# An adder convolution: TensorE sums x by columns for the group norm, features become 16 rows of 512, and one feature per chunk moves to ScalarE

## The diff under test

In the loop, ScalarE's sum pass over x falls away. Instead TensorE takes each 128x128 block of x as weights and multiplies it with one column of constants, 32 blocks accumulated in one PSUM column (`sum_cols`); VectorE copies the column, and TensorE adds it over the partitions. The deviation term of the mean falls away too: the squares are now taken about the mean over all partitions. Features are written as 16 rows of 512 columns (8192), each tap reading x from its own column, where before they were one run of 8224 columns and TensorE picked the tap's columns. In the 55 preparing chunks the split of features goes from 224 D and 64 A to 223 D and 65 A; the 9 late chunks keep 219 and 69. The step tables and the strings are set anew.

```diff
-        feat_d = sb("feat_d", [P, D_SLOTS, FEAT], BF16)
-        feat_a = sb("feat_a", [P, A_SLOTS, FEAT], BF16)
+        feat_d = sb("feat_d", [P, D_SLOTS, ROWS * W], BF16)
+        feat_a = sb("feat_a", [P, A_SLOTS, ROWS * W], BF16)
...
+        def taken(source, tap):
+            kh, kw = tap // 3, tap % 3
+            return xt[:, bass.ds(source + kh * QP, FEAT)].rearrange("p (r c) -> p r c", c=QP)[:, :, kw:kw + W]
+        def feature(feat, slot):
+            return feat[:, slot, :].rearrange("p (r c) -> p r c", c=W)
...
-        EVICT_AT = 9
+        EVICT_AT = 8
-        MEAN_STEPS = (79, 86, 114, 121)
-        COPY_STEPS = (85, 91, 119, 126)
+        MEAN_STEPS = (52, 71, 113, 124)
+        COPY_STEPS = (56, 75, 122, 127)
-        BLUR_STEPS = (1, 3, 5, 7, 10, 11, 13, 16, 18, 19, 21, 24, 25, 27, 28, 31, 35, 37, 39, 40, 45, 45, 47, 48, 52, 53, 55, 57, 59, 61,
-            64, 67, 70, 73, 74, 75, 78, 79, 80, 82, 85, 87, 89, 91, 92, 94, 96, 98)
+        BLUR_STEPS = (1, 1, 4, 5, 6, 9, 15, 17, 20, 20, 25, 26, 27, 29, 32, 34, 42, 43, 44, 49, 49, 52, 53, 54, 59, 63, 64, 65, 65, 68,
+            68, 68, 69, 77, 79, 80, 81, 83, 84, 87, 89, 89, 91, 91, 98, 100, 101, 104)
-        X_SUM_STEP = 71
-        X_SQUARE_STEP = 75
+        COL_STEPS = (12, 14, 14, 14, 14, 15, 16, 17, 18, 20, 21, 23, 27, 27, 28, 30, 33, 34, 34, 37, 38, 39, 41, 41, 42, 42, 42, 45, 46,
+            47, 47, 48)
+        COLS_COPY_STEP = 52
+        REFLECT_STEP = 48
+        X_SQUARE_STEP = 68
...
-                if step == X_SUM_STEP:
+                if step == REFLECT_STEP:
                     reflect(g + 1, 1 - p)
-                    x_sum(g + 1, 1 - p)
...
-                        nc.scalar.activation(feat_a[:, slot, :], xt[:, bass.ds(source + (tap // 3) * QP, FEAT)], ACT.Relu,
+                        nc.scalar.activation(feature(feat_a, slot), taken(source, tap), ACT.Relu,
...
+            def copy_cols(g):
+                dve.wait_ge(cols_summed, g - AHEAD)
+                nc.vector.tensor_scalar(x_cols[:, :], scal[:, 4:5], -float(P) / GROUP_N, None, ALU.mult).then_inc(cols_copied, 1)
...
-                        nc.vector.tensor_scalar(feat_d[:, slot, :], xt[:, bass.ds(source + (tap // 3) * QP, FEAT)],
+                        nc.vector.tensor_scalar(feature(feat_d, slot), taken(source, tap),
...
+            def sum_cols(g, p, n):
+                i, c = n // (W // P), n % (W // P) * P
+                if n == 0:
+                    pe.wait_ge(x_loaded, 16 * (g - AHEAD) + 16)
+                ins = nc.tensor.matmul(scal[:, 4:5], rows_of[p][:, i, 2 + c:2 + c + P], mean_m[:, 0:1], start=(n == 0), stop=(n == COL_PARTS - 1),
+                                       skip_group_check=True)
+                if n == COL_PARTS - 1:
+                    ins.then_inc(cols_summed, 1)
+            def loop_x_mean(g, n):
+                if n == 0:
+                    pe.wait_ge(cols_copied, g - AHEAD)
+                    pe.wait_ge(copied2, 2 * g - 2)
+                    nc.tensor.matmul(scal[:, 0:1], mean_m, x_cols[:, :], start=True, stop=True).then_inc(sum1, 1)
+                else:
+                    pe.wait_ge(x_seen, g + 1)
+                    nc.tensor.matmul(scal[:, 1:2], mean_sq_m, x_stats[:, 1:2], start=True, stop=True).then_inc(sum1, 1)
...
-                            at = ((SETS * j + s) * RPB + r) * QP + kw
+                            at = ((SETS * j + s) * RPB + r) * W
```

More of the change, by code:

```diff
@@ L42 @@
 PREP_MAKERS = (
[L43 to L50, removed]
+    "DDADDDDADDDADDDDDDADDDDADADDADDDDDDA",
+    "DDADDADDDDDDDADADDDADDADDDDDDADDDDDA",
+    "DDDADDDADDADDDDDDADDDDDADADADDDDADDD",
+    "ADDDDADDDDDDDAADDDDDDDAADDDADDDDDDDA",
+    "DADDDADDDADDDDADDDDADADDDDADDDDADDDA",
+    "DDDDDDADADDDDADDADDDDDDAADDDDDADDDDA",
+    "DDDDADDDADDDDADADDDDADDADDDDDADDDDAD",
+    "DADDDDDDADDDDDDADDADDDADDDDADADDDDAD",
 )
 LATE_MAKERS = (
-    "DDDADDDADDDADDDDADDDADDDDADDDADDDADD",
-    "DADDDADDDADDDDADDDADDDADDDADDDADDDAD",
+    "DDDADDDADDDDADDDADDDADDDDADDDADDDADD",
+    "DADDDADDDDADDDADDDADDDADDDADDDADDDAD",
     "DDADDDADDDDADDDADDDADDDADDDADDDDADDD",
     "ADDDADDDADDDADDDDADDDADDDADDDADDDADD",
-    "DADDDADDDADDDDADDDADDDADDDADDDADDDAD",
+    "DADDDADDDDADDDADDDADDDADDDADDDADDDAD",
     "DDDADDDADDDADDDADDDADDDDADDDADDDADDD",
@@ L74 @@
 PAIRS = TILES // 2
+COL_PARTS = TILES * (W // P)
 def home(g):
@@ L241, in build @@
         spread = sb("spread", [P, 4], F32)
+        x_cols = sb("x_cols", [P, 1], F32)
         coef1 = sb("coef1", [P, 2, 3], F32)
@@ L301, in build @@
         wide_step, wide_ready = sem("wide_step"), sem("wide_ready")
+        cols_summed, cols_copied = sem("cols_summed"), sem("cols_copied")
         x_seen, x1_seen, act_step = sem("x_seen"), sem("x1_seen"), sem("act_step")
@@ L312, in build @@
         setup_v, setup_t, neg_ready = sem("setup_v"), sem("setup_t"), sem("neg_ready")
+        def taken(source, tap):
[3 more added lines that the diff above has]
+            return feat[:, slot, :].rearrange("p (r c) -> p r c", c=W)
         block = ctx.enter_context(nc.Block())
         FINISH_AT = 0
-        EVICT_AT = 9
-        S_STEPS = (106, 111, 115, 118, 122, 126, 130, 134, 138)
-        S_HI_STEP = 11
-        S_TAKE_STEP = 10
+        EVICT_AT = 8
+        S_STEPS = (112, 113, 115, 120, 121, 123, 131, 134, 139)
+        S_HI_STEP = 8
+        S_TAKE_STEP = 7
         S_LO_STEP = 13
-        MEAN_STEPS = (79, 86, 114, 121)
-        COPY_STEPS = (85, 91, 119, 126)
+        MEAN_STEPS = (52, 71, 113, 124)
+        COPY_STEPS = (56, 75, 122, 127)
         CENTRE_STEP = 133
-        BLUR_STEPS = (1, 3, 5, 7, 10, 11, 13, 16, 18, 19, 21, 24, 25, 27, 28, 31, 35, 37, 39, 40, 45, 45, 47, 48, 52, 53, 55, 57, 59, 61,
-            64, 67, 70, 73, 74, 75, 78, 79, 80, 82, 85, 87, 89, 91, 92, 94, 96, 98)
-        X1_STEPS = (17, 43, 55, 82, 95, 106)
-        QUANTISE_STEP = 138
-        CLIP_STEP = 140
-        X_SUM_STEP = 71
-        X_SQUARE_STEP = 75
+        BLUR_STEPS = (1, 1, 4, 5, 6, 9, 15, 17, 20, 20, 25, 26, 27, 29, 32, 34, 42, 43, 44, 49, 49, 52, 53, 54, 59, 63, 64, 65, 65, 68,
+            68, 68, 69, 77, 79, 80, 81, 83, 84, 87, 89, 89, 91, 91, 98, 100, 101, 104)
+        X1_STEPS = (26, 50, 63, 85, 95, 111)
+        QUANTISE_STEP = 136
+        CLIP_STEP = 139
+        COL_STEPS = (12, 14, 14, 14, 14, 15, 16, 17, 18, 20, 21, 23, 27, 27, 28, 30, 33, 34, 34, 37, 38, 39, 41, 41, 42, 42, 42, 45, 46,
[3 more added lines that the diff above has]
+        X_SQUARE_STEP = 68
         X1_SQUARE_STEP = 113
@@ L512, in _, with loop_first_coefs @@
             coefs_x1 = [two(scale2, moment[:, 4:5], neg_half[:, :], ALU.pow), two(shift2, moment[:, 3:4], scale2, ALU.mult)]
+            def loop_first_coefs(g, p, at):
+                wait_counted(pool, copied1, 2 * g + 2)
+                chain(at, coefs_x(p), coefs1_ready)
             def first_coefs(g, p, at):
@@ L535, in _ @@
                     g = 2 * pair + p
-                    first_coefs(g + 1, 1 - p, 5 * g + 3)
-                    second_coefs(g, 5 * g + 6)
+                    loop_first_coefs(g + 1, 1 - p, 4 * g + (3 + AHEAD))
+                    second_coefs(g, 4 * g + (5 + AHEAD))
         @block.scalar
@@ L568, in x_sum @@
             def x_sum(g, p):
-                if isinstance(g, int) and g < AHEAD:
+                if g < AHEAD:
                     act.wait_ge(x_early_loaded[p], 16 * (g // EARLY_HOMES) + 16)
@@ L572, in x_sum @@
                     act.wait_ge(x_loaded, 16 * (g - AHEAD) + 16)
-                if not isinstance(g, int):
-                    act.wait_ge(q_stored, 32 * (g - 1))
-                elif g:
+                if g:
                     act.wait_ge(x_seen, g)
@@ L582, in x_square @@
             def x_square(g, p):
-                act.wait_ge(act_step, 1 if isinstance(g, int) and g == 0 else 2 * g)
-                nc.scalar.activation(junk(g), rows_of[p][:, :, 2:2 + W], ACT.Square, bias=x_stats[:, 0:1],
+                if isinstance(g, int):
+                    act.wait_ge(act_step, 2 * g if g else 1)
+                else:
+                    act.wait_ge(copied1, 2 * g + 1)
+                    act.wait_ge(q_stored, 32 * (g - 1))
+                mean = x_stats[:, 0:1] if isinstance(g, int) else moment[:, 0:1]
+                nc.scalar.activation(junk(g), rows_of[p][:, :, 2:2 + W], ACT.Square, bias=mean,
                                      accum_out=x_stats[:, 1:2]).then_inc(x_seen, 1)
@@ L591, in x1_square @@
                                      accum_out=x1_stats[:, 0:1]).then_inc(act_step, 1)
-                act.wait_ge(act_step, 2 * g + 3)
+                act.wait_ge(act_step, 2 * g + 3 if isinstance(g, int) else g + (AHEAD + 2))
                 if isinstance(g, int):
@@ L831, in prep_step @@
             def prep_step(g, p, step):
+                if step == COLS_COPY_STEP:
+                    copy_cols(g + 1)
                 if step in COPY_STEPS:
@@ L985, in sum_feature @@
```

(10 more changed lines are left out.)

## The computation

```python
def per_out(wk):                     # one output channel: 32 channels x 9 taps
    return -jnp.sum(jnp.abs(pr - wk[None, :, None]), axis=1)
...
x = x + blur5x5(_gn(x))
x = x + adder3x3(quantise(_gn(x)), quantise(weight)) * INPUT_SCALE
```

## The kernel as it stood

| | before |
|---|---|
| profiled execution | 33743.52 us |
| span of the trace | 33741.7 us |
| VectorE (DVE) busy | 33076.8 us, 98% |
| ScalarE (ACT) busy | 32565.7 us, 97% |
| TensorE (PE) busy | 27322.9 us, 81% |
| GpSimd (POOL) busy | 3035.5 us, 9% |
| TensorE clock granted, mean | 0.945 of full |

### Its profile

One profiled execution on the slowest core, in us unless ns is written; L12 is line 12 of the kernel. 1 busy time (PEld: TensorE's weight loads), 2 busy tenths in 40 slices (PEclk: granted clock), 3 DMA queues, 4 the chain that ended last, 5 costly groups with the idle time before them and its releaser, 6 DMA issues.

```text
span 33741.7 us, 745266 instructions
## 1 busy us (share of the span) xinstructions
PE 27322.9 (81%) x319724; PEld 9858.5 (29%) x320300; DVE 33076.8 (98%) x15360; ACT 32565.7 (97%) x7918; POOL 3035.5 (9%) x1161
## 2 busy tenths in 40 slices
PE   8888888888888888888888888888888888766666
PEld 2222222222222222222322222223222222222222
DVE  5999999999999999999999999999999999999999
ACT  5999999999999999999999999999999999999999
POOL 2110000101000011011000000100010001000000
PEclk8999999999999999999999999999999999999899
DMA  4111111111111111111111111111111111111110
GB/s 134 40 45 47 40 43 44 45 43 40 49 43 41 43 46 43 42 40 49 43 40 43 46 43 43 40 49 43 40 45 44 43 43 40 43 23 22 23 25 17
DMA packets 706863, 1447.61 MB, mean 43 GB/s; under 512 B 152852, under 2 KB 284436, under 8 KB 695376
## 3 DMA queue, kind: packets, MB, share of 16 engines
q1 hardware_dynamic: 703568, 1398.62, 16.4%
HBM read 694.31 MB, written 672.14 MB: 40 GB/s over the span
## 4 chain that ended last, share of the span: by engine, by line
DVE 43%; issue 39%; PE 10%; ACT 6%; POOL 2%; DVEq 0%; ACTq 0%; DMA 0%; SPq 0%; POOLq 0%; PEld 0%
DVE feat_d L852 42%; ACT feat_a L672 6%; PE sums L991 6%; PE blurred L908 2%; POOL coef L498 1%; POOL spread L498 1%; PE blurred L912 1%; PE sums L927 0%; PE sums L928 0%; ACT res L609 0%; PE sums L934 0%; DVE q_int L771 0%; DVEq L851 0%; PE sums L1002 0%; PE blurred L927 0%
## 5 line engine op out<-in xcount | busy, mean ns | idle before, releaser
L852 DVE TENSOR_SCALAR feat_d<-xt,qw 128x8224 bf16 x14291 | 32527.3, 2354 | 244.6 <-PE sums L991 239.9
L672 ACT ACTIVATE feat_a<-xt,neg_qw 128x8224 bf16 (+1 forms) x4141 | 29365.1, 7155 | 701.4 <-PE sums L991 690.4
L991 PE MATMUL sums<-feat_d,sel 128*32 128x512 bf16 x228656 | 15600.7, 402 | 3842.0 <-DVE feat_d L852 3735.0
L991 PEld LDWEIGHTS sums<-feat_d,sel 128*32 128x32 bf16 x228656 | 5479.6, 100 | 14610.6 <-DVE feat_d L852 8574.3
L991 PE MATMUL sums<-feat_a,sel 128*32 128x512 bf16 x66256 | 4804.7, 414 | 1971.5 <-ACT feat_a L672 1967.5
L908 PE MATMUL blurred<-xin,kept 128*128 128x512 f32 x7040 | 3952.1, 643 | 0.0
L991 PEld LDWEIGHTS sums<-feat_a,sel 128*32 128x32 bf16 x66256 | 1658.2, 102 | 5002.2 <-ACT feat_a L672 2653.7
L498 POOL TENSOR_TENSOR spread<-x_stats,moment 128x1 f32<-128x1 f32 x257 | 779.1, 3031 | 24431.5 <-DVE moment L754 19893.4
L908 PEld LDWEIGHTS blurred<-xin,kept 128*128 128x128 f32 x7040 | 1062.3, 188 | 1523.4 <-issue 1486.9
L498 POOL TENSOR_TENSOR coef<-moment,neg_half 128x1 f32<-128x1 f32 x257 | 1259.6, 4901 | 1626.0 <-DVE moment L756 841.3
L912 PE MATMUL blurred<-halo,kept 20*128 20x512 f32 x1760 | 1022.4, 661 | 0.0
(11 more groups left out here) (115 smaller groups left out, 4252.0 us busy)
## 6 DMA issues: line engine op xcount, KB each, us to landing
res<-x_scratch SPq DMA_DIRECT2D x4096, 64.0 KB, 2.1
out<-res SPq DMA_DIRECT2D x4096, 64.0 KB, 1.9
xin<-x SPq DMA_DIRECT2D x122, 2048.0 KB, 9.4
x_scratch<-xin SPq DMA_DIRECT2D x120, 2048.0 KB, 7.5
xt<-q_scratch SPq DMA_DIRECT2D x256, 578.2 KB, 9.4
q_scratch<-q_int SPq DMA_DIRECT2D x256, 514.0 KB, 8.9
halo<-xin SPq DMA_DIRECT2D x2310, 12.0 KB
xt<-x SPq DMA_DIRECT2D x8, 2048.0 KB, 9.4
```

The source lines that it names most:

```text
L672: nc.scalar.activation(feat_a[:, slot, :], xt[:, bass.ds(source + (tap // 3) * QP, FEAT)], ACT.Relu, bias=neg_qw[:, (u * FU + f) * TAPS + ...
L852: nc.vector.tensor_scalar(feat_d[:, slot, :], xt[:, bass.ds(source + (tap // 3) * QP, FEAT)], qw[:, (u * FU + f) * TAPS + tap:(u * FU + f) ...
L991: ins = nc.tensor.matmul(sums[32 * j:32 * j + 32, u % 2, r * W:(r + 1) * W], sel[:, s * (FU + 1) + f, :], feat[:, slot, at:at + W], start= ...
```

## Forecast, written ahead of the run

VectorE was taken to set the loop's pace, ScalarE close behind. Saving 225 us gave 33,497 us; giving back about 1 us a chunk for TensorE waits gave 33,545 us, 0.5% faster, range 33,430 to 33,720 us.

## Measured

Run time went down by 1.1%.

The changed kernel took 33367.32 us (median of 4 runs, 33362.9 to 33372.69) against 33730.24 us before: a ratio of 0.9894, with a 95% interval of 0.9879 to 0.9908. That is 363 us less, 1.1%.

The account below looks back on a forecast made before the run.

Parts of the forecast that it names:

- this sum: VectorE's saved work: 55 loop chunks at 3.8 us plus nine late chunks at 1.8 us, 225 us in all.
- 8 ns a feature for the narrower rows: On VectorE, the 32 columns that fall away save about 8 ns on each of 223 features a chunk.
- copies that cost nothing: On VectorE, two column copies a chunk were to cost about 0.15 us, taken off the saving.
- the wait for TensorE: VectorE in the loop: longer waits for TensorE, which frees feature slots later, give back about 1 us a chunk.
- ScalarE's room: ScalarE in the loop: 2.4 us less work a chunk and 14 us of slack, so no cap on the saving.
- their cost: TensorE's 64 column products: 24 to 56 us a chunk, which its idle 86 us hold.
- The strongest counter-case: TensorE's extra work uses up four feature slots; VectorE waits 10 us a chunk, not 5; 34,050 us (slower: 0.12).

## Looking back

### Why the prediction was right in direction and wrong in size

**The main cause of the outcome is less work on VectorE, the engine that sets the pace.** Its busy time fell by 213.6 us (33076.8 to 32863.2) of the 380.6 us by which the profiled span fell. One feature fewer in each of 55 chunks is 55 x 2.276 = 125 us, and narrower features, 6.3 ns less on each of 14236, are 89 us; the 110 added column copies of 0.15 us leave no mark on the total. The forecast had 225 us for this sum. Its closeness is in part luck: it took 8 ns a feature for the narrower rows (its own 0.275 ns a column times 32 columns is 8.8), some 25 us too much in all, and charged some 16 us for copies that cost nothing.

Two runs bear the cause out. With narrow features alone the kernel before was 0.42% faster; with the moved feature given back to VectorE the changed kernel lost 0.58%. Together that is 1.00% of the 1.06% measured, each taken against the kernel before on the same chip. Each is more than VectorE's work alone would give (0.26% and 0.37%), but their intervals hold it. The rest of the change brought little: on one chip the kernel took 33491.76 us with narrow features alone and 33461.53 us with everything but the moved feature, 30 us, with runs that overlap.

**The step that failed is the wait for TensorE.** The prediction gave back about 1 us a chunk (48 us), as TensorE's added products would free feature slots later. Instead VectorE's idle time fell by 167.0 us (664.9 to 497.9), and the waits for freed slots from 239.9 to 28.2 us. The term had the wrong sign: in a window of 23000 us TensorE was busier than before, 435 against 430 us a chunk, and VectorE waited less. Part of the gain was lost in a wait that the prediction did not have: for the second norm's variance VectorE waited 83.7 us in that window, where it was 31.0 us before, mostly because GpSimd was held up (last part).

**What took the waits away stays open in the main.** With the old strings and steps put into the changed kernel (split 224 to 64), slots were waited for 129.0 us in a window of 23000 us, against 41.5 us with the new ones, and the kernel took 0.9973 of before against 0.9952. That points to the new order, but the traces are of two chips and the intervals overlap. The new order alone, put into the kernel before with x's mean and variance at their old steps, made it 0.49% slower. So the order needs another part of the change beside it; moving x's statistics to steps 48 to 75 and the narrow features were not told apart. Taking away TensorE's wait for GpSimd at the first norm alone changed nothing (ratio 0.9998). How much of the waits belongs to the chip is open too: the kernel before took 33730, 33628 and 33708 us in three comparisons, so some 100 us of the 363 may not appear elsewhere.

**ScalarE's room was judged rightly, but not far enough.** The prediction said that ScalarE would have 2.4 us less to do a chunk, and that its slack of 14 us wouldn't cap the saving. In a window of 23000 us its busy time fell from 503.8 to 501.5 us a chunk. It even holds the moved feature without losing the sum pass: with that pass put back and the column products left out, the kernel took 0.9906 of before, against 0.9894, with ScalarE 99% busy. So no gain from the column sums is shown, and their cost, 40 us of TensorE a chunk with its issue gaps, was as harmless as forecast.

**The strongest counter-case didn't come.** TensorE's extra products and its early wait for x were to cost VectorE 10 us of waiting a chunk where it had 5; VectorE's idle time was 2.5 us a chunk. The 34,050 us given for this case adds the whole 10 us a chunk to 33,497 us; from 5 to 10 us it would have been about 33,770 us.

### What to carry to other kernels

Where one engine is busy for 98% of the span, sum up its own work first: that was forecast to within 12 us here (225 against 213.6), though with errors that partly cancelled. Treat waits as a separate term with its own sign: the mean load of the engine that frees the slots gave the wrong one here. And when a change bundles a new part with a new schedule and a new split, put each back by itself: here the part that names the change brought no gain clear of the noise, and the new schedule alone made the kernel slower.

### What the runs showed of the hardware

**GpSimd can be passed over by VectorE for a long time, and VectorE paid for it.** The one-column power operation of GpSimd took 4901 ns on average before the change and 15355 ns after it:

```profile
L498 POOL TENSOR_TENSOR coef<-moment,neg_half 128x1 f32<-128x1 f32 x257 | 1259.6, 4901 | 1626.0 <-DVE moment L756 841.3
L512 POOL TENSOR_TENSOR coef<-moment,neg_half 128x1 f32<-128x1 f32 x257 | 3946.2, 15355 | 17768.7 <-DVE moment L780 17300.6
```

Its timeline in the changed kernel (start us, duration us, what):

```profile
5207.95 90.58 POOL L512 TENSOR_TENSOR coef<-moment,neg_half 128x1 f32<-128x1 f32 x1 [156.13 <-DVE moment L780]
5298.71 0.19 POOL L512 TENSOR_TENSOR coef<-moment,coef 128x1 f32<-128x1 f32 x1 [0.18 <-POOL coef L512]
...
5299.37 0.19 POOL L512 TENSOR_TENSOR spread<-x_stats,moment 128x1 f32<-128x1 f32 x1
```

VectorE's timeline of the same stretch:

```profile
5207.66 83.96 DVE L878 TENSOR_SCALAR feat_d<-xt,qw 128x8192 bf16 x37
5291.49 0.19 DVE L782 COPY moment<-scal 128x1 f32<-128x1 f32 x1
5291.56 6.93 DVE L878 TENSOR_SCALAR feat_d<-xt,qw 128x8192 bf16 x3
5300.96 0.16 DVE L784 TENSOR_SCALAR moment<-scal 128x1 f32<-128x1 f32 x1 [2.46 <-PE scal L935]
```

The one-column operation ends at 5207.95 + 90.58 = 5298.53, just when VectorE's 41 instructions end (5291.56 + 6.93 = 5298.49) and it has to wait; the next one then takes 0.19 us. The Trainium skill ("SBUF — State Buffer", section "SBUF: two separate sides") says that VectorE in a 2-port mode and GpSimd take a shared port pair as an exclusive lock for a whole instruction, and that the other blocks. The trace fits this, though no run here isolates the port, and it shows that GpSimd can be passed over for 41 instructions on end. Elsewhere the same operation took 4.40 us beside 37 unbroken features (GpSimd's timeline, then VectorE's):

```profile
15450.27 4.40 POOL L512 TENSOR_TENSOR coef<-moment,neg_half 128x1 f32<-128x1 f32 x1 [156.12 <-DVE moment L780]
```

```profile
15450.01 83.92 DVE L878 TENSOR_SCALAR feat_d<-xt,qw 128x8192 bf16 x37
```

It ended at 15454.67, about where the second of these features did (15450.01 + 2 x 83.92 / 37 = 15454.55). So GpSimd can get in between two features, and what decides whether it does is not shown.

The power operation's own result was not needed for long, but GpSimd works out the spread of the second norm only behind it (at 5299.37), and VectorE waited 2.46 us for the variance that TensorE sums from it. In the window 4000:27000 of the changed kernel 28 of these operations lasted over 90 us. Each was followed by this wait, 69.0 us in all. All of VectorE's waits for the second norm's variance in that window, before and after the change (us in total, times, longest):

```profile
DVE moment L760 <- PE scal L890: 31.0, 18, 2.6
DVE moment L784 <- PE scal L935: 83.7, 39, 2.6
```

So the larger part of the 114 us that VectorE was still idle in that window came from GpSimd being passed over.

**TensorE came back from a stop at half its clock.** Before the change, TensorE waited at step 86 for GpSimd's spread, which ran for 11.23 us beside five unbroken features. GpSimd's timeline of the kernel before:

```profile
15130.78 11.23 POOL L498 TENSOR_TENSOR spread<-x_stats,moment 128x1 f32<-128x1 f32 x1 [182.02 <-DVE moment L754]
```

TensorE's timeline of the same stretch:

```profile
15132.93 1.07 PE L991 MATMUL sums<-feat_d,sel 128*32 128x512 bf16 x16 [0.30 <-DVE feat_d L852]
15142.43 0.59 PE L889 MATMUL scal<-spread,kept 128*128 128x1 f32 x2 [8.44 <-POOL spread L498]
...
15143.38 1.90 PE L991 MATMUL sums<-feat_d,sel 128*32 128x512 bf16 x16
15145.21 2.07 PE L912 MATMUL blurred<-halo,kept 20*128 20x512 f32 x2
15147.21 1.90 PE L991 MATMUL sums<-feat_d,sel 128*32 128x512 bf16 x16
...
15156.63 1.06 PE L991 MATMUL sums<-feat_d,sel 128*32 128x512 bf16 x16
```

The windows of the same trace around it; the column after POOL's is the granted clock:

```profile
15126.00:15134.00 8.00, 7.70 (x100) 2.66 (x92) 8.00 (x6) 8.00 (x2) 3.22 (x1) 1.00 0.26 67
15134.00:15142.00 8.00, 0.00 (x0) 0.00 (x0) 7.95 (x4) 7.78 (x2) 8.00 (x1) 0.67 0.00 0
15142.00:15152.00 10.00, 9.57 (x64) 3.46 (x68) 4.88 (x3) 2.05 (x3) 1.13 (x5) 0.58 0.01 2
15156.00:15166.00 10.00, 10.00 (x116) 3.54 (x118) 10.00 (x5) 9.27 (x3) 0.00 (x0) 1.00 0.01 2
```

After 8.44 us of standing still, the 16 matmuls of a feature took 1.90 us where they took 1.07 us ahead of it, and the granted clock was 0.58 on average, mostly the lower of the two levels (1.2 of 2.4 GHz). While TensorE stood still the granted clock was 0.67 on average (15134 to 15142). In the slow stretch VectorE was busy for 4.88 of 10 us. Here a stop cost the stop and the slow catching up behind it. Yet with this wait for the spread left out the kernel took 0.9998 of before, so its time did not hang on such stops.
